# Moving seven weight sums, a fourth bank for Hadamard matmuls, and early tiles clamped by GpSimd

## The edit

Of the 17 weight sums that ScalarE did beside the output projection, 10 stay there and 7 go to the steps of gate and up. Hadamard matmuls use four PSUM banks in turn in place of three once the last weight sum is over. In each step of the second rotation ScalarE widens quantised tiles ahead of scaling weights, where it did so behind it, and VectorE rotates ahead of clamping. Early down tiles (made ternary during gate and up) are up to 16 in place of 10, with other numbers; VectorE's one pass for each becomes two passes by GpSimd, a clamp from int8 to int8 in place and a conversion to fp8. One cost in the table goes from 3.45 to 3.43 us.

```diff
@@ -49,7 +49,8 @@
 WO0, WO1 = -32, -16
 NS = 24
 RING = 6
-SUMS_ATT = "av" * 5 + "v" * 14 + "a" * (10 + 8 + 40 + 17)
+EARLY = [0, 1, 2, 3] + list(range(6, 54, 4))
+SUMS_ATT = "av" * 5 + "v" * 14 + "a" * (10 + 8 + 40 + 10)
 
 
 class Own:
@@ -138,10 +139,10 @@
 
 def entry_table():
     ents, at_step, jobs, first = [], [], [], {}
-    count, last, turn = {"a": 0, "v": 0, "t": 0}, {}, [0]
+    count, last, turn = {"a": 0, "v": 0, "t": 0, "p": 0}, {}, [0]
     sums = iter([(kind, i) for kind in "gud" for i in range(64)])
     sums_left = {"g": 64, "u": 64, "d": 64}
-    JOB, COPY, EARLY = 3.35, 0.84, 10
+    JOB, COPY = 3.35, 0.84
 
     def add_job(what, entry, eng, slots):
         count[eng] += 1
@@ -149,6 +150,7 @@
         turn[0] += 1
         jobs.append(Job(len(jobs), what, entry, entry.i if entry else len(ents) - 1, eng, count[eng],
                         slot, last.get(slot)))
+        jobs[-1].scaled = count["t"] + count["p"]
         last[slot] = jobs[-1]
 
     def add_sum(eng, slots):
@@ -158,7 +160,7 @@
 
     def add_early(what, slots):
         first[what] = Early(what)
-        add_job(what, None, "t", slots)
+        add_job(what, None, "p", slots)
         jobs[-1].early, first[what].job = first[what], jobs[-1]
 
     def add(what, step, slots):
@@ -195,8 +197,8 @@
                 add_sum("a", slots)
                 dma += JOB
                 sd = s
-            elif nd < EARLY and sd and not sums_left["d"] and s > sd + 3 and dma + JOB + COPY <= pe:
-                add_early(("d", 4 * nd), slots)
+            elif nd < len(EARLY) and sd and not sums_left["d"] and s > sd + 3 and dma + JOB + COPY <= pe:
+                add_early(("d", EARLY[nd]), slots)
                 nd += 1
                 dma += JOB + COPY
             else:
@@ -225,7 +227,7 @@
 
 def sums_done(kind, eng):
 
-    return max([j.count for j in JOBS if j.eng == eng != "t" and
+    return max([j.count for j in JOBS if j.eng == eng and eng in "av" and
                 "gud".index(j.what[0]) <= "gud".index(kind)], default=0)
 
 
@@ -245,10 +247,10 @@
 
 
 STEP_SUM = [None] + [1 + max(s for s in range(NGU) for j in jobs_of_step(s)
-                             if j.eng != "t" and j.what[0] == kind) for kind in "ud"]
+                             if j.eng in "av" and j.what[0] == kind) for kind in "ud"]
 for m in (1, 2):
     assert min(s for s in range(NSTEP) for j in jobs_of_step(s)
-               if j.what[0] == "gud"[m] and j.eng == "t") > STEP_SUM[m] + 1
+               if j.what[0] == "gud"[m] and j.eng in "tp") > STEP_SUM[m] + 1
 
 
 class Transform:
@@ -350,12 +352,12 @@
         self.todo = [("four", q, q, 0) for q in range(16)]
         self.todo += [("two", i, i + m, m) for m in (1, 2, 4, 8) for i in range(16) if not i & m]
         self.finals, self.tiles, self.at_final = [], [], []
-        self.t_had, self.t_max, self.t_q, self.t_qc = [], [], [], []
+        self.t_had, self.t_max, self.t_q, self.t_qc, self.bank = [], [], [], [], []
         self.t_fold = self.t_col = self.t_bc = self.spare = None
 
 
 def unit_us(s):
-    return 3.45 * (len(STEPS_GU[s][2]) if s < NGU else 1)
+    return 3.43 * (len(STEPS_GU[s][2]) if s < NGU else 1)
 
 
 def vector_us(s):
@@ -366,7 +368,7 @@
 
 
 def scalar_us(s):
-    n = sum(2.05 if j.eng == "t" else 2.15 for j in jobs_of_step(s) if j.eng in "ta")
+    n = sum(2.05 if j.eng in "tp" else 2.15 for j in jobs_of_step(s))
     if s < NGU:
         return n + 0.65 * len(STEPS_GU[s][2]) * (STEPS_GU[s][0] == "g")
     return n + 2.9 * ((s - NGU) % 16 == 15)
@@ -391,6 +393,8 @@
                 ab -= 1.95
             while (len(x.t_had) < len(x.tiles) and nt < 3 and ab > 0
                    and x.at_final[len(x.t_had) // 4] + 2 <= s):
+                ring = 3 if s < STEP_SUM[2] + 4 else 4
+                x.bank.append(4 + len(x.t_had) % ring)
                 x.t_had.append(s)
                 nt, ab = nt + 1, ab - 0.62
         vb = min(vb, 0.0) + unit_us(s) + 0.22 * nt - vector_us(s)
@@ -451,12 +455,13 @@
         x.free = [x.spare, x.M] + list(x.A)
         begin = NGU + 64 * x.g
         assert all(x.t_qc[q] < begin + q for q in range(16)), (x.g, x.t_qc, begin)
-    assert xs[1].t_bc < NGU + 62
+    assert xs[1].t_bc <= NGU + 62
     return xs, mixes
 
 
 ROT, MIXES = rotations()
 DOWN_FIRST = STEP_SUM[2] + 2 < ROT[0].t_col
+assert DOWN_FIRST or all(x.bank[i] < 7 for x in ROT for i in range(64))
 assert DOWN_FIRST or ROT[0].t_bc + 2 < STEP_SUM[2] and STEP_SUM[2] + 2 < NGU
 
 
@@ -667,6 +672,7 @@
     s_x1s, s_x1l = SEM("x1_saved"), [SEM(f"x1_loaded{i}") for i in range(5)]
     s_wfl = [SEM(f"wf_loaded{i}") for i in range(8)]
     s_wsc, s_ter = SEM("weight_scaled"), SEM("weight_ternary")
+    s_pcl = SEM("early_clamped")
     s_es = {i: SEM(f"early_stored{i}") for i in sorted({j.slot for j in JOBS if j.early})}
     s_st = [SEM(f"tern_stored{i}") for i in range(RING)]
     s_tl = [SEM(f"tern_loaded{i}") for i in range(RING)]
@@ -1090,10 +1096,13 @@
 
         def hadamard_tile(x, i):
             q, j = x.tiles[i]
-            u = x.b_hb + i
+            last = max([k for k in range(i) if x.bank[k] == x.bank[i]], default=-1)
             t.wait_ge(s_mix[x.g], i // 4 + 1)
-            t.wait_ge(s_hbe, u - 2)
-            t.matmul(out=ps[4 + u % 3][:, 0:512], lhsT=hpm_t[:, 0:128],
+            t.wait_ge(s_hbe, x.b_hb + last + 1)
+            if x.bank[i] == 7 and last < 0:
+                t.wait_ge(s_sc2, 3)
+                t.wait_ge(s_bcc, 4 + x.g)
+            t.matmul(out=ps[x.bank[i]][:, 0:512], lhsT=hpm_t[:, 0:128],
                      rhs=GS[x.idx[q]][:, j * 512:(j + 1) * 512], start=True,
                      stop=True).then_inc(s_hb, 1)
 
@@ -1495,19 +1504,13 @@
         mixed, up_done = {}, [{}, {}]
 
         def clamp(e):
-            v.wait_ge(s_wsc, e.job.count)
+            v.wait_ge(s_wsc, e.job.scaled)
             wait_slot(v, e)
             if e.i == 2:
                 v.wait_ge(s_x1, NCH)
             v.tensor_scalar(out=tq[e.slot][:].rearrange("p j c -> p (j c)"),
                             in0=wfb[e.job.slot][:].bitcast(I8T)[:, 0:D], scalar1=1.0, scalar2=-1.0,
                             op0=OP.min, op1=OP.max, saturate=False).then_inc(s_ter, 1)
-
-        def clamp_early(e):
-            v.wait_ge(s_wsc, e.job.count)
-            v.tensor_scalar(out=early_tile(e), in0=wfb[e.job.slot][:].bitcast(I8T)[:, 0:D],
-                            scalar1=1.0, scalar2=-1.0, op0=OP.min, op1=OP.max,
-                            saturate=False).then_inc(s_ter, 1)
 
         def stats(src, c):
             for i in range(4):
@@ -1787,12 +1790,10 @@
             if step < NGU:
                 gate_up(step)
             maxima(step)
+            rotate(step)
             for j in jobs_of_step(step):
                 if j.entry:
                     clamp(j.entry)
-                elif j.early:
-                    clamp_early(j.early)
-            rotate(step)
             if step < NGU:
                 continue
             d = step - NGU - 17
@@ -2059,7 +2060,7 @@
             q, j = x.tiles[i]
             u = x.b_hb + i
             s.wait_ge(s_hb, u + 1)
-            s.activation(out=GS[x.idx[q]][:, j * 512:(j + 1) * 512], in_=ps[4 + u % 3][:, 0:512],
+            s.activation(out=GS[x.idx[q]][:, j * 512:(j + 1) * 512], in_=ps[x.bank[i]][:, 0:512],
                          func=AF.Copy).then_inc(s_hbe, 1)
 
         def absolute(x, j):
@@ -2087,6 +2088,9 @@
                 for i in range(64):
                     if x.t_had[i] == step:
                         mixed_out(x, i)
+                for i in range(16):
+                    if x.t_qc[i] == step:
+                        widen(x, i)
 
         def beside_last(step):
             for x in XF:
@@ -2096,10 +2100,6 @@
                 for i in range(x.nq):
                     if x.t_qc[i] == step:
                         widen(x, i)
-            for x in ROT:
-                for i in range(16):
-                    if x.t_qc[i] == step:
-                        widen(x, i)
 
         for step in range(WO0, 0):
             if step == -7:
@@ -2109,7 +2109,7 @@
             if step == -12:
                 sum_some(1)
             wo_copy(int(step >= WO1), step - (WO1 if step >= WO1 else WO0))
-            if step < -19 or step < -13 and step % 2:
+            if step < -13 and step % 2:
                 sum_some(1)
             beside_last(step)
         n_gate = 0
@@ -2230,7 +2230,13 @@
                 p.dma_start(out=copy_of(e.what), in_=tq[e.slot][:].rearrange("p j c -> p (j c)")
                             ).then_inc(s_st[e.slot], 16)
             elif j.early:
-                p.wait_ge(s_ter, j.count)
+                w8 = wfb[j.slot][:].bitcast(I8T)[:, 0:D]
+                p.wait_ge(s_wsc, j.scaled)
+                p.tensor_scalar(out=w8, in0=w8, scalar1=1.0, scalar2=-1.0, op0=OP.min,
+                                op1=OP.max).then_inc(s_pcl, 1)
+                p.wait_ge(s_pcl, 2 * j.count - 1)
```

(2 more changed lines are left out.)

## What the kernel has to compute

```python
def weight_quant(w):
    scale = jnp.clip(jnp.mean(jnp.abs(w)), EPS)
    return jnp.clip(jnp.round(w / scale), -1.0, 1.0) * scale
def act_quant(x):
    scale = 127.0 / jnp.clip(jnp.max(jnp.abs(x), axis=-1, keepdims=True), EPS)
    return jnp.clip(jnp.round(x * scale), -128.0, 127.0) / scale
def h_bitlinear(x, w):
    return jnp.einsum('bsh,oh->bso', act_quant(fwht(x)), weight_quant(w))
# w_gate, w_up: (8192, 2048); w_down: (2048, 8192)
h_bitlinear(silu(h_bitlinear(h, w_gate)) * h_bitlinear(h, w_up), w_down)
x = x + layernorm(attention(layernorm(x)))      # attention ends with @ Wo
x = x + layernorm(ffn(layernorm(x)))
```

## Where the time went without the edit

| | before |
|---|---|
| median of 3 runs | 2373.21 us (2256.33 to 2540.94) |
| profiled execution, its own time | 2259.46 us |
| its span, slowest core | 2257.9 us (cores 2239.4 to 2257.9) |
| TensorE matmul busy | 2095.7 us (93%) |
| VectorE busy | 1296.0 us (57%) |
| ScalarE busy | 1203.8 us (53%) |
| GpSimd busy | 87.8 us (4%) |
| DMA moved | 542.38 MB, 240 GB/s |

### Its profile

One profiled execution on the slowest core, in us unless ns is written; L12 is line 12 of the kernel. 1 busy time (PEld: TensorE's weight loads), 2 busy tenths in 40 slices (PEclk: granted clock), 3 DMA queues, 4 the chain that ended last, 5 costly groups with the idle time before them and its releaser, 6 DMA issues.

```text
span 2257.9 us, 30476 instructions; the slowest of 8 cores (2239.4 to 2257.9 us)
## 1 busy us (share of the span) xinstructions
PE 2095.7 (93%) x10264; PEld 976.7 (43%) x10264; DVE 1296.0 (57%) x1838; ACT 1203.8 (53%) x1308; POOL 87.8 (4%) x156
## 2 busy tenths in 40 slices
PE   4889989999886989999999999999989899999998
PEld 2444435554433444444444444444434344444443
DVE  4665143455525667644444677879867798576002
ACT  3643664444426577877776555553652666873000
POOL 1000000000000001000000000000010011110000
PEclk9999999999998999999999999999999999999999
DMA  8668699869868258998988989996862597984223
GB/s 284 216 223 265 194 242 254 220 206 217 207 159 275 92 176 294 307 343 303 329 299 303 321 285 331 315 323 224 298 209 77 208 302 258 327 305 149 75 75 116
DMA packets 95061, 542.38 MB, mean 240 GB/s; under 512 B 11261, under 2 KB 11517, under 8 KB 40638
## 3 DMA queue, kind: packets, MB, share of 16 engines
q1 hardware_dynamic: 62574, 441.23, 57.9%
q0 software_dynamic: 14768, 67.22, 12.9%
q10 hardware_dynamic: 17568, 31.99, 4.9%
HBM read 532.10 MB, written 41.94 MB: 254 GB/s over the span
## 4 chain that ended last, share of the span: by engine, by line
PE 71%; DMA 9%; DVE 8%; issue 6%; ACT 5%; ACTq 0%; DVEq 0%; SPq 0%; POOLq 0%
PE ps L1154 33%; PE ps L1162 15%; PE ps L921 4%; PE ps L942 4%; DMA wfb<-wut 3%; DMA wfb<-wdt 3%; PE ps L887 2%; PE ps L812 2%; PE ps L862 2%; PE ps L1026 2%; PE ps L899 2%; ACT wfb L2015 1%; DMA wq_s<-wq 1%; PE ps L1086 1%; PE ps L1096 1%
## 5 line engine op out<-in xcount | busy, mean ns | idle before, releaser
L1154 PE MATMUL ps<-xq,tq 128*128 128x512 bf16 x4096 | 899.1, 381 | 2.0 <-DVE tq L1502 1.9
L1154 PEld LDWEIGHTS ps<-xq,tq 128*128 128x128 fp8e4 x4096 | 401.4, 98 | 490.1 <-issue 15.6
L2015 ACT ACTIVATE wfb<-wfb,is_col 128x2048 int8<-128x2048 f32 x192 | 382.6, 1997 | 123.3 <-DMA wfb<-wut 84.6
L1162 PE MATMUL ps<-tq,P 128*128 128x512 fp8e4 x1920 | 427.7, 383 | 11.4 <-ACT P L2074 9.4
L1816 ACT ACTIVATE wfb<-wfb 128x2048 f32<-128x2048 f32 x173 | 329.4, 1905 | 185.7 <-DMA wfb<-wdt 75.6
L1162 PEld LDWEIGHTS ps<-tq,P 128*128 128x128 bf16 x1920 | 189.0, 99 | 245.2 <-issue 25.6
L1502 DVE TENSOR_SCALAR tq<-wfb 128x2048 fp8e4<-128x2048 int8 x182 | 222.0, 1220 | 72.2 <-ACT wfb L2015 71.6
L1760 DVE TENSOR_TENSOR P<-ps,bc_g 128x512 f16<-128x512 f32 x128 | 88.1, 688 | 165.2 <-PE ps L1154 164.8
L2129 ACT ACTIVATE sig_scr<-P 128x512 f16<-128x512 f16 x128 | 79.1, 623 | 169.5 <-DVE P L1760 166.8
L1767 DVE SCALAR_TENSOR_TENSOR P<-ps,s,P 128x512 f16<-128x512 f32 x128 | 94.9, 747 | 94.8 <-PE ps L1154 94.6
L1026 PE MATMUL ps<-wo_s,P_T 128*128 128x512 bf16 x512 | 119.9, 394 | 14.5 <-ACT a_t L1996 11.0
(11 more groups left out here) (225 smaller groups left out, 2072.8 us busy)
## 6 DMA issues: line engine op xcount, KB each, us to landing
wfb<-wgt SPq DMA_DIRECT2D x128, 1024.0 KB, 8.1
wfb<-wut SPq DMA_DIRECT2D x128, 1024.0 KB, 9.2
wfb<-wdt SPq DMA_DIRECT2D x128, 1024.0 KB, 8.5
tq<-tern_d ACTq DMA_DIRECT2D x74, 256.0 KB, 2.9
tern_d<-tq POOLq DMA_DIRECT2D x54, 256.0 KB, 7.5
tern_gu<-tq POOLq DMA_DIRECT2D x48, 256.0 KB, 7.3
tq<-tern_gu ACTq DMA_DIRECT2D x48, 256.0 KB, 4.4
xin<-x_pre SPq DMA_DIRECT2D x8, 1024.0 KB, 8.7
```

Source lines behind the costliest of these rows:

```text
L1154: mm = t.matmul(out=ps[k % 4][:, 0:512], lhsT=tq[e.slot][:, j, :], rhs=xq[g][:, j, :], start=(j == 0), stop=(j == 15))
L1162: mm = t.matmul(out=ps[bank][:, 0:512], lhsT=XQ_DST[2 + g][k4][:, kk * 512 + tok * 128: kk * 512 + tok * 128 + 128], rhs=w[:, kk * 512:(kk ...
L2015: s.activation(out=w.bitcast(I8T)[:, 0:D], in_=w, func=AF.Copy, scale=is_col[:, m:m + 1]).then_inc(s_wsc, 1)
```

## Measured

The edit saved 1.3% of the run time.

| | before | after |
|---|---|---|
| median, all runs | 2314.77 us (4 runs) | 2227.52 us (4 runs) |
| profiled execution, its own time | 2259.46 us | 2223.5 us |
| span by core | 2239.4 to 2257.9 us | 2216.6 to 2221.9 us |
| GpSimd busy | 87.8 us | 152.8 us |

The ratio of after to before is 0.9871, with a 95% interval of 0.9843 to 0.9899: 1.3% faster, about 29 us. The medians lie further apart because they hold executions in which some cores ran at a lower clock; the ratio leaves those out.

The account below looks back on a forecast made before the run. TensorE, busy 93% of the span, sets the end, and its idle time can be won. Terms 11 + 6 + 5 + 4 - 4 = 22 us off the profiled 2259.46 give 2237 us, range 2206 to 2272.

Parts of the forecast that it names:

- the other way: Slower case: GpSimd passes of 10 us hold early tiles' buffers, TensorE waits at the down projection's start; 2340 us, slower by over 2%: 0.09.
- Output projection: Attention's output projection: seven sums fewer take back TensorE's 11.0 us behind ScalarE's copies and about 6 of 14.2 behind normalised rows.
- The row given for the loads: Profile row cited for the output projection: sums cost 1905 ns each and waited 75.6 us for down-weight loads over the whole kernel.
- What is added: Gate and up: seven loads and five more early tiles move in, clamps go from VectorE to GpSimd; 4 us for lost overlap.
- Fourth bank: Hadamard matmuls wait 12.8 us for their banks; a fourth, coming only after the last weight sum, wins 5 us.
- Widening first: Down projection waits 9.4 us for widened tiles; widening ahead of scaling gives perhaps 4 us.

## Afterwards

### Why the prediction's total came near and its terms were wrong

**Main cause.** The kernel became 29 us faster (ratio 0.9871) because ScalarE does seven weight sums fewer beside the attention's output projection. That part alone, put into the kernel before, gave a ratio of 0.9864 (interval 0.9791 to 0.9937), and took the stage from the first matmul of the output projection to the first of gate from 172.1 to 148.9 us. ScalarE works through its list in order: before, a sum that waited 11.7 us for its 1 MB load held back the copy behind it, and TensorE waited 5.6 us for the bank. Everything else in the change adds up to a few us lost: beside the seven sums alone, gate and up took 22.2 us longer (980.7 to 958.5) and down 13.1 us less (461.4 to 474.5), and the profiled executions took 2223.5 and 2220.66 us.

**The total.** The forecast was 2237 us, 22 below the profiled 2259.46, with a range of 2206 to 2272; measured were 2227.52, and 29 us by the ratio. The sum was about the distance from the profiled execution. Held against the median on record before, 2373.21 us, the same 2237 reads as a fall of 136 us, which no term claimed. The time named for the other way, 2340 us, does not follow from its own numbers: 300 us of GpSimd in a stretch of 170 leave 130 over, and no run shows a pass of 10 us.

**Output projection, forecast 11 + 6 = 17 us, measured 24.0.** The mechanism was right and the size too small. TensorE's 11.0 us behind ScalarE's copies went entirely, its 14.2 us behind the normalised rows fell by 8.8, and the projection's matmuls took 116.1 us in place of 119.9, since fewer of them ran behind a pause at the lower clock: before, 16 of them behind a pause of 5.6 us took 6.0 us, and 16 behind one of 1.3 us took 3.6. These three make 23.6 us. The last term was left out though the granted clock from 620 to 700 us was 0.91 before; it was 0.98 after. The row given for the loads was of another stage: the 75.6 us are waits for down weights, and here ScalarE waited 26.4 us for up weights.

**What is added, forecast 4 us, measured 19.** This is the step that failed. The forecast charged 4 us for lost overlap of loads as seven sums and five more early tiles moved into gate and up, and nothing for what GpSimd's two passes on each early tile do to VectorE; of GpSimd it priced only its own time, passes of up to 10 us that hold buffers. The passes took 2.0 to 2.1 us each. What they did was hold up VectorE: a 128x2048 addition or subtraction beside one took 2.5 to 2.9 us in place of 1.2. VectorE emptied TensorE's banks late, behind that came ScalarE's sigmoids and its copies out of the Hadamard banks, and TensorE waited 28.9 us in this stage in place of 16.3 with VectorE clamping. The lower clock behind the pauses makes up most of the rest, since the gate and up matmuls took 903.4 us on that core in place of 899.1. With one VectorE pass for each of the same fifteen tiles, gate and up took 961.5 us in place of 980.7, and the kernel's ratio to before was 0.9781, about 20 us better than the change as it was made. Moving 18 us of clamps off VectorE made its other work from 1560 to 1760 us longer by an estimated 31 us, which is the sum over its operations of their count times the difference of their means in the two runs. Nor was VectorE as short of time there as the forecast took it to be: its 92.33 us of a hundred are from 1500 to 1600 us, and all ten early tiles of before were clamped after 1600, where it was busy 71.8.

The Trainium skill says in "SBUF — State Buffer", section "Who interferes with whom", that a VectorE instruction with two inputs in SBUF contends with a GpSimd instruction that reads SBUF, and that the contention is an exclusive lock. The trace agrees: the addition that began at 1649.29 us beside a GpSimd clamp ending at 1650.72 took 2.52 us, close to the 1.43 us that were left of the clamp and its own 1.22; operations with an input in PSUM stayed at 0.75 us. Two inputs are not needed for it in this trace: masking a tile of 16-bit numbers, with one input in SBUF, took 2.37 us beside a pass in place of 0.68.

**Fourth bank, forecast 5 us, measured about 1.** With three banks gate and up took 981.9 us in place of 980.7. ScalarE's copies were late by more than one bank makes up for, behind sigmoids that waited up to 11.7 us for VectorE. Whether the bank is worth its 5 us without GpSimd's passes stays open.

**Widening first, forecast 4 us, measured none.** With widening put back behind scaling, down took 461.4 us, as with the change. With ten early tiles in place of fifteen, and widening first, the wait of 11.6 us for widening had turned into 10.3 us for the conversion and load of the first down tiles. A wait that ends last in the profile hides the one behind it.

**Not in the sum: the early tiles in down.** They were taken for a cost alone. Fifteen in place of ten, with 0 to 3 among them, shortened down by 10.6 us (472.0 to 461.4) and lengthened gate and up by 14.8 (965.9 to 980.7). Most of the 14.8 is put down to GpSimd, since with VectorE clamping the fifteen took about 3 us more than the seven sums alone with their ten (961.5 beside 958.5); ten on VectorE with all else of the change were not tried.

**Chances.** Within 2% was given 0.77, and 1.3% is within. The range held because errors cancelled, which is luck: the terms for what is added (15 us) and for the bank and widening (8 us) were too good, and the projection (7 us), the early tiles in down (11 us) and what the sums alone gave there (6 us) were too small or missing. Why down gained those 6 us with the sums alone stays open for the most part: on the slowest core a wait of 3.3 us for VectorE went, and the wait for widening grew by 2.2.

### What to carry to other kernels

Work that waits for a load does not belong on an in-order engine between the copies that free another engine's banks; count the pauses, and the lower clock behind them. Work moved from VectorE to GpSimd is not free where VectorE works beside it on tiles in SBUF: here f16 operations on two such tiles and the masking of one went from 1.2 and 0.7 us to over 2, while those that read PSUM did not change. Look at the mean time of VectorE's operations before and after, not only at its count of them. And try the parts of a bundle one by one: here one part won what the whole won, another cost about 20 us, and a third, the number and choice of early tiles, won some 10 that the second hid.

### What the runs showed that was not expected

GpSimd's pass over 128x2048 int8 took 2.03 us for a clamp and 2.09 for a conversion to fp8, against 1.22 for VectorE's single pass that does both: 3.4 times as long for the pair, where the forecast's worst case was 10 us a pass. The slowing goes both ways, as the conversion that ran beside two VectorE operations took 2.70 us and others 1.89.
